# Attention scores of a tile in one batch on TensorE, and a new order of softmax work on the other engines

### Which function is being tuned?

```python
qkv = jnp.clip(jnp.einsum('bsd,ed->bse', hidden_states, w_qkv), -8.0, 8.0)
q, k, v = jnp.split(qkv, 3, axis=-1)
q = _layer_norm(q, q_ln_w, q_ln_b)
k = _layer_norm(k, k_ln_w, k_ln_b)
...
scores = jnp.einsum('bqhd,bkhd->bhqk', q, k) * scale      # 32 heads of 32
scores = jnp.where(causal[None, None], scores + bias[None], -jnp.inf)
probs = jax.nn.softmax(scores, axis=-1)
attn = jnp.einsum('bhqk,bkhd->bqhd', probs, v).reshape(B, S, D)
return jnp.einsum('bsd,ed->bse', attn, w_out)
```

### What was edited?

The scores of tile t-1 are issued in one batch ahead of the V products of tile t, where they stood in eight parts between the first sixteen of them. The first two transposes of probabilities stand together. In the weighing of the values the loops over the sequence and the head pair are exchanged. GpSimd subtracts the maximum of all four groups before it splits the next tile's activations; ScalarE takes the first exponential before its split. VectorE clips both halves of V after all four groups are normalized.

```diff
--- before.py
+++ after.py
@@ -730,30 +730,29 @@
                 pe.wait_ge(act_loaded[0], acts_in(F, 0, 0))
                 lora_u(0, 0)
 
-            def score(t, i, u, step):
-
-                if step >= 8:
-                    return
-                half, chunks = step // 4, (2 * (step % 4), 2 * (step % 4) + 1)
-                if step == 0:
-                    pe.wait_ge(q_loaded, 16 * t + 16)
-                    pe.wait_ge(k_loaded, 16 * t + 16)
-                    if isinstance(t, int) and t == 0:
-                        for w in range(2):
-                            pe.wait_ge(tr_ready[w], uses(V, 0) + 1)
-                    else:
-                        pe.wait_ge(scores_biased, 4 * t + 1)
-                if step == 4 and not (isinstance(t, int) and t == 0):
-                    pe.wait_ge(tr_ready[1 - u], uses(V, i + u) + 1)
-                for c in chunks:
-                    for g in (2 * half, 2 * half + 1):
-                        rows = slice(DH * g, DH * g + DH)
-                        for s in range(2):
-                            last = nc.tensor.matmul(xps[g][s * S:(s + 1) * S, c * S:(c + 1) * S],
-                                                    q_in[rows, c, s * S:(s + 1) * S], k_in[rows, c, s * S:(s + 1) * S],
-                                                    start=True, stop=True)
-                        if c == KC - 1:
-                            last.then_inc(scores_done, 1)
+            def scores_all(t, i, u):
+
+                pe.wait_ge(q_loaded, 16 * t + 16)
+                pe.wait_ge(k_loaded, 16 * t + 16)
+                if isinstance(t, int) and t == 0:
+                    for w in range(2):
+                        pe.wait_ge(tr_ready[w], uses(V, 0) + 1)
+                else:
+                    pe.wait_ge(scores_biased, 4 * t + 1)
+                    for w in range(2):
+                        pe.wait_ge(pT_ready[w], 2 * t + 1)
+                for half in range(2):
+                    if half and not (isinstance(t, int) and t == 0):
+                        pe.wait_ge(tr_ready[1 - u], uses(V, i + u) + 1)
+                    for c in range(KC):
+                        for g in (2 * half, 2 * half + 1):
+                            rows = slice(DH * g, DH * g + DH)
+                            for s in range(2):
+                                last = nc.tensor.matmul(xps[g][s * S:(s + 1) * S, c * S:(c + 1) * S],
+                                                        q_in[rows, c, s * S:(s + 1) * S], k_in[rows, c, s * S:(s + 1) * S],
+                                                        start=True, stop=True)
+                            if c == KC - 1:
+                                last.then_inc(scores_done, 1)
 
             def turn_probs(t, g):
                 pe.wait_ge(probs_ready, 4 * t + g + 1)
@@ -764,9 +763,10 @@
                                                scores[:, h:h + 2, :].rearrange("p h k -> p (h k)"), ident[:, :])
                 last.then_inc(pT_done, 1)
 
-            def turn_early(t, i, u, step):
-                if step in (9, 10):
-                    turn_probs(t, step - 9)
+            def turn_early(t, step):
+                if step == 5:
+                    turn_probs(t, 0)
+                    turn_probs(t, 1)
 
             def products(p, u, c, dst, cols, close, between=nothing):
 
@@ -784,13 +784,16 @@
             def main(p, t, i, u):
                 pe.wait_ge(act_hi_ready[u], uses(p, i) + 1)
                 pe.wait_ge(act_lo_ready[u], uses(p, i) + 1)
+                late = None
+                if p == V and not (isinstance(t, int) and t == 0):
+                    late = (t - 1, i + u - 1, 1 - u)
+                if p == O and isinstance(t, int) and t == 0:
+                    late = (NT - 1, PAIRS - 1, 1)
+                if late:
+                    scores_all(*late)
                 for c in range(2):
                     pe.wait_ge(acc_free[c], NT * p + t + 1)
-                    between = nothing
-                    if p == V and not (isinstance(t, int) and t == 0):
-                        between = partial((score, turn_early)[c], t - 1, i + u - 1, 1 - u)
-                    if p == O and isinstance(t, int) and t == 0:
-                        between = partial((score, turn_early)[c], NT - 1, PAIRS - 1, 1)
+                    between = partial(turn_early, late[0]) if late and c else nothing
                     products(p, u, c, acc[c][:, :], slice(c * 512, (c + 1) * 512), True, between).then_inc(acc_done[c][u], 1)
 
             def main_combine(t, i, u):
@@ -860,9 +863,9 @@
 
                     def weigh_v(g):
                         pe.wait_ge(pT_ready[g % 2], 2 * t + g // 2 + 2)
-                        for n in range(4):
-                            hp = 4 * g + n
-                            for s in range(2):
+                        for s in range(2):
+                            for n in range(4):
+                                hp = 4 * g + n
                                 col = hp // 2 % 4 * P + s * S
                                 last = nc.tensor.matmul(xps[2 + hp // 8][S * (hp % 2):S * (hp % 2) + S, col:col + S],
                                                         v_bd[:, s, hp, :], pT_sb[:, g % 2, n, s * S:(s + 1) * S], start=True, stop=True)
@@ -1001,25 +1004,28 @@
                     act.wait_ge(turned[1 - u], uses(V, i + u) + 1)
                 nc.scalar.activation(pT_sb[:, g % 2, :, :].rearrange("p a n -> p (a n)"), xps[g % 2][:, :], ACT.Copy).then_inc(pT_ready[g % 2], 1)
 
-            def exponentials(t):
-                for g in range(4):
+            def exponentials(t, groups):
+                for g in groups:
                     act.wait_ge(shifted, 4 * t + g + 1)
                     part = scores[:, 8 * g:8 * g + 8, :]
                     nc.scalar.activation(part, part, ACT.Exp).then_inc(exp_ready, 1)
 
             def main(p, t, i, u):
+                late = None
+                if p == V and not (isinstance(t, int) and t == 0):
+                    late = (t - 1, i + u - 1, 1 - u)
+                if p == O and isinstance(t, int) and t == 0:
+                    late = (NT - 1, PAIRS - 1, 1)
+                if late:
+                    exponentials(late[0], (0,))
                 if not (isinstance(t, int) and t == NT - 1):
                     split_act(p, t + 1, i + u, 1 - u)
                 else:
                     split_act(p + 1, 0, 0, 0)
-                if p == V and not (isinstance(t, int) and t == 0):
-                    exponentials(t - 1)
+                if late:
+                    exponentials(late[0], (1, 2, 3))
                     for g in range(2):
-                        copy_probs(t - 1, i + u - 1, 1 - u, g)
-                if p == O and isinstance(t, int) and t == 0:
-                    exponentials(NT - 1)
-                    for g in range(2):
-                        copy_probs(NT - 1, PAIRS - 1, 1, g)
+                        copy_probs(*late, g)
                 if p in (Q, K):
                     act.wait_ge(var_ready, NT * p + t + 1)
                     nc.scalar.activation(std_rstd[:, 0:1], mean_var[:, 1:2], ACT.Sqrt, bias=eps_col[:, 0:1]).then_inc(std_ready, 1)
@@ -1207,9 +1213,9 @@
                 bias_max(t, 2)
                 normalize(t, 1)
                 bias_max(t, 3)
-                clip(0)
                 normalize(t, 2)
                 normalize(t, 3)
+                clip(0)
                 clip(1)
 
             def main(p, t, i, u):
@@ -1418,14 +1424,14 @@
                     nc.gpsimd.tensor_tensor(part, part, smax[:, 8 * g:8 * g + 8].unsqueeze(2).to_broadcast([P, 8, S]), ALU.subtract).then_inc(shifted, 1)
 
             def main(p, t, i, u):
-                if not (isinstance(t, int) and t == NT - 1):
-                    split_act(p, i + u, 1 - u)
-                else:
-                    split_act(p + 1, 0, 0)
                 if p == V and not (isinstance(t, int) and t == 0):
                     shift(t - 1)
                 if p == O and isinstance(t, int) and t == 0:
                     shift(NT - 1)
+                if not (isinstance(t, int) and t == NT - 1):
+                    split_act(p, i + u, 1 - u)
+                else:
+                    split_act(p + 1, 0, 0)
                 if p == Q and isinstance(t, int) and t == NT - 1:
                     build_alibi(0)
                 if p == K and isinstance(t, int):
```

More of the change, by code:

```diff
@@ L1420, in main @@
             def main(p, t, i, u):
+                if p == V and not (isinstance(t, int) and t == 0):
+                    shift(t - 1)
+                if p == O and isinstance(t, int) and t == 0:
+                    shift(NT - 1)
                 if not (isinstance(t, int) and t == NT - 1):
@@ L1424, in main @@
                     split_act(p + 1, 0, 0)
[L1425 to L1428, removed]
                 if p == Q and isinstance(t, int) and t == NT - 1:
```

### Where does the old version spend its time?

The page is one execution under the profiler, slowest core; times in us unless marked ns, Lnnn a source line. Parts: engine busy times, 40 slices in busy tenths (PEclk is TensorE's granted clock), DMA queues, the critical chain, the costliest instruction groups (busy, mean ns, idle before and its releaser), DMA issues.

```text
span 1788.3 us, 32821 instructions
## 1 busy us (share of the span) xinstructions
PE 1719.2 (96%) x11482; PEld 1421.9 (80%) x11483; DVE 787.0 (44%) x1449; ACT 667.7 (37%) x1212; POOL 357.1 (20%) x267
## 2 busy tenths in 40 slices
PE   6998989889999999999999999999999999999999
PEld 5876767667888888887666677788888999999988
DVE  5676666644333333334555556531112332333332
ACT  5675666654333343334444444422222222101010
POOL 0111111012121321232222223321212222111110
PEclk8999999999999999999999999999999999999999
DMA  8674646551232333334333333233435545232331
GB/s 300 241 285 171 228 181 221 199 185 61 104 106 94 106 115 104 110 95 142 106 106 110 112 113 111 96 136 134 164 130 148 121 125 117 79 117 91 104 110 58
DMA packets 154150, 243.04 MB, mean 136 GB/s; under 512 B 84060, under 2 KB 100444, under 8 KB 153572
## 3 DMA queue, kind: packets, MB, share of 16 engines
q1 hardware_dynamic: 144868, 233.75, 40.1%
q10 hardware_dynamic: 9216, 8.39, 1.4%
HBM read 178.90 MB, written 63.20 MB: 135 GB/s over the span
## 4 chain that ended last, share of the span: by engine, by line
PE 72%; issue 12%; DVE 6%; ACT 3%; DMA 3%; POOL 2%; SPq 1%; ACTq 0%; DVEq 0%; POOLq 0%
PE acc L777 43%; PE acc L652 11%; PE wps L777 6%; DVE wc L1127 2%; PE xps L884 2%; DMA la_raw<-in_L_cond_lora_A_w 2%; PE xps L709 2%; POOL nat L1418 2%; PE wps L684 1%; PE xps L627 1%; PE xps L867 1%; DVE c_sum L1155 1%; PE xps L752 1%; DMA wc_raw<-in_L_cond_weight 1%; PE xps L763 1%
## 5 line engine op out<-in xcount | busy, mean ns | idle before, releaser
L777 PE MATMUL acc<-w_hi,act_hi 128*128 128x512 f32 (+1 forms) x1280 | 501.1, 392 | 2.7 <-DVE w_lo L1170 1.8
L777 PE MATMUL acc<-w_lo,act_hi 128*128 128x512 f32 (+1 forms) x1280 | 494.9, 387 | 0.0
L777 PE MATMUL acc<-w_hi,act_lo 128*128 128x512 f32 (+1 forms) x1280 | 494.8, 387 | 0.0
L1388 POOL TENSOR_TENSOR act_lo<-act_raw,act_hi 128x1024 fp32r<-128x1024 f32 x92 | 224.3, 2438 | 970.6 <-ACT act_hi L983 970.6
L777 PEld LDWEIGHTS acc<-w_hi,act_hi 128*128 128x128 f32 x1280 | 240.8, 188 | 49.0 <-issue 3.4
L652 PE MATMUL acc<-wc,x_st 128*128 x1024 | 256.7, 403 | 21.2 <-DVE c_sum L1155 9.7
L777 PEld LDWEIGHTS acc<-w_hi,act_lo 128*128 128x128 f32 x1280 | 240.7, 188 | 43.5
L777 PEld LDWEIGHTS acc<-w_lo,act_hi 128*128 128x128 f32 x1280 | 241.2, 188 | 42.0
L652 PEld LDWEIGHTS acc<-wc,x_st 128*128 128x128 f32 x1024 | 190.0, 191 | 73.6 <-issue 35.9
L1221 DVE TENSOR_SCALAR nat<-acc 128x512 f32<-128x512 f32 x64 | 44.3, 692 | 247.4 <-PE acc L777 247.4
L983 ACT ACTIVATE act_hi<-act_raw 128x1024 fp32r<-128x1024 f32 x92 | 98.7, 1073 | 68.0 <-PE wps L845 67.1
(11 more groups left out here) (145 smaller groups left out, 2312.0 us busy)
## 6 DMA issues: line engine op xcount, KB each, us to landing
wc_raw<-in_L_cond_weight SPq DMA_DIRECT2D x64, 512.0 KB, 6.3
x_tr<-xT_d SPq DMA_DIRECT2D x48, 512.0 KB, 3.3
act_raw<-cT_d SPq DMA_DIRECT2D x48, 512.0 KB, 3.8
gl_st<-g_d SPq DMA_DIRECT2D x64, 136.5 KB, 2.7
x_in<-in_x SPq DMA_DIRECT2D x16, 512.0 KB, 3.7
xT_d<-x_tr SPq DMA_DIRECT2D x16, 512.0 KB, 3.8
cT_d<-cT_sb ACTq DMA_DIRECT2D x64, 128.0 KB, 2.7
w_raw<-in_L_attn_w_qkv SPq DMA_DIRECT2D x16, 512.0 KB
```

The costliest lines, as they stand in the source:

```text
L777: last = nc.tensor.matmul(dst, a[:, u, k, :], w[:, k, cols], start=(k == 0 and n == 0), stop=(close and k == KC - 1 and n == 2))
L1388: nc.gpsimd.tensor_tensor(act_lo[:, u, :, :], act_raw[:, u, :, :], act_hi[:, u, :, :].bitcast(F32), ALU.subtract).then_inc(act_lo_ready[u], 1)
```

### How fast was the old version?

| | before |
|---|---|
| time, median of 3 runs | 1788.19 us (1787.12 to 1790.26) |
| the profiled execution's own time | 1790.05 us |
| its span in the profile | 1788.3 us |
| busy PE (matmuls) | 1719.2 us, 96% |
| busy PEld (weight loads) | 1421.9 us, 80% |
| busy DVE (VectorE) | 787.0 us, 44% |
| busy ACT (ScalarE) | 667.7 us, 37% |
| busy POOL (GpSimd) | 357.1 us, 20% |
| granted TensorE clock, mean | 0.995 of full speed |

### What did the forecast say?

TensorE was taken to set the time in the V phase; savings of 2.1 + 0.3 + 0.2 + 0.1 = 2.7 us a tile, discounted to 2.4, times 16 = 38 us, gave 1750 us (1737 to 1768).

### Faster or slower?

The kernel now needs 2.3% less time.

The changed kernel takes 1748.95 us (median of 4 runs, 1746.1 to 1750.32), the kernel before 1789.22 us in the same session (1787.12 to 1792.74). The ratio is 0.9771, 95% interval 0.975 to 0.9791: 40 us less. The spans of the two profiled executions differ by 1788.3 - 1747.2 = 41.1 us.

What follows compares the result with a forecast made beforehand.

Steps and rivals of the forecast that it cites:

- Scores: V phase: eight parts cost 4.6 us a tile, one batch lasts 2.1 us; saved 1.3 to 2.3 us, 2.1 taken.
- The feared case: Scores batch: short matmuls start 0.034 to 0.042 us apart, 128 take 5.4 us against 4.6; 1795 us; chance of slower 0.05.
- The waits: Before the weighing: copies of turned probabilities come earlier, done before the products end; saved 0.3 us a tile.
- the change is worth what it takes off TensorE's own stream: V phase: TensorE sets the time almost throughout, so whatever leaves its stream counts, sixteen times.
- the sum: Savings per tile: 2.1 + 0.3 + 0.2 + 0.1 = 2.7 us, discounted to 2.4 us.
- The weighing: Weighing of the values: new loop order alternates output halves, 0.0 to 0.15 us less per group, about 0.2 us a tile.
- The joined transposes: First two transposes of probabilities standing together on TensorE: saved 0.1 us a tile.
- The clip at the end: VectorE: moving the clip out of the middle helps the copies come earlier, within the 0.3 us a tile for waits.
- The discount of 0.3 us a tile: Batch's start: new waits while the previous tile's bank is still being copied; lowers 2.7 to 2.4 us a tile.

### Why was the prediction right?

Two terms: "the stage" is the stretch from the first to the last bias addition on the scores, 15 tiles long; a "turned block" is a block of the next phase's weights that TensorE transposes in every second tile.

The forecast was 1750 us (1737 to 1768), the result 1748.95 us. The main cause: TensorE's stream in the V phase became 2.7 us shorter per tile (21.24 to 18.54 us in a tile without a turned block of weights), mostly because the scores are issued in one batch, and this shows in the time only because GpSimd and ScalarE now start the softmax before they split activations. With the batch alone the kernel took 1799.82 us against 1793.24, that is 0.35% more; with the order of the other engines alone 1786.95 us, 0.36% less; with both 2.3% less.

- **Scores, 2.1 us a tile forecast: right.** The forecast took eight parts of 0.39 us and 0.19 us of slower products beside each, 4.6 us in all, and 2.1 us for a batch. The batch lasts 2.41 us from its start to the next product (1077.68 to 1080.09), so 2.2 us are saved. Its 64 instructions per half take 1.16 us, 0.018 us apart where 0.016 was taken. The feared case, long runs that start 0.034 to 0.042 us apart, didn't come. That the cost hangs on the changes between big products and scores was shown by putting the scores back in four parts: the stage grew by 10.7 us, 0.7 us a tile, for three more changes. The Trainium skill, page TensorEngine Tiling (Array Packing), section Key Properties, says "Mode switching requires drain". The traces agree with that so far as 128-row products and 32 x 64 scores are two such modes and a change costs about 0.25 us; no run separates the drain from other causes of that cost.
- **The waits, 0.3 us a tile forecast for the new order: the size stands, the weight of it was missed.** 0.3 us is what the order is worth beside the old position of the scores (alone it brought 6.3 us, 0.4 a tile). But the step "the change is worth what it takes off TensorE's own stream" held only thanks to the new order. In the kernel before, the chain spread of V, high part, GpSimd's split of 2.38 us, subtraction, exponential, VectorE's work on the later groups, fourth subtraction and exponential, copy reached the weighing 17.25 us into the tile, while TensorE's stream reached it a few tenths of a microsecond earlier (0.22 us idle). Two bounds of almost one length: shortening the one alone buys nothing. With the batch alone TensorE waited 36.6 us in the V phase instead of 4.4, and two tiles at full clock took 43.79 us instead of 43.77. With the whole change except the order on GpSimd and ScalarE the kernel took 1808.61 us, 0.82% above before. So the order is worth 0.36% by itself and about 3% beside the batch (1.0082 to 0.9771); some of these 3% is the price of asking for the transposed probabilities earlier in that program, since from the batch alone (1.0035) to the change it is 2.6%. GpSimd's and ScalarE's orders were never put back one by one. The forecast counted the order as a small term of a sum, where it is a condition of the large one; it came out right because both parts are in the change. To this extent the close number is luck: nothing in the sum said that the 2.1 us would have been lost without the new order.
- **The weighing, 0.2 us a tile forecast: about right.** Sixteen instructions took 0.66 us in the old loop order and 0.61 in the new, four times a tile; the stage is 1.9 us longer with the old order put back (0.13 us a tile). The times, 1751.14 us with it back, can't confirm it.
- **The joined transposes, 0.1 us a tile forecast: smaller.** Two groups of four took 0.44 and 0.45 us apart and take 0.87 us together in the chains of waits, 0.02 us less. They were not put back alone.
- **The clip at the end: nothing.** Put back in the middle, the kernel took 1747.02 us and the stage 295.3 us instead of 295.2. It never stood in front of the fourth exponential.
- **The discount of 0.3 us a tile for new waits at the batch was too much.** The second half of the batch waits for the copy of the previous tile's output, but only about 0.1 us (1.16 + 1.16 us of work in 2.41). Without the discount the sum is 2.7 us a tile, and this is what the tile without a turned block shows; over the 15 tiles of the stage it is 42.4 / 15 = 2.8 us.

### What carries over to other kernels?

Before a term is taken off the busiest engine, trace the longest chain of the other engines to the same wait and write down how much later it would end if the engine were faster; an engine that is 96% busy can still be held by a second bound of almost the same length. Work that a following tile needs (a split of its activations) belongs behind the work that the present tile waits for, even on engines that are 20 to 40% busy. Gather small matmuls of another tile shape in one run instead of weaving them in: by four parts instead of one stretch each change cost about 0.25 us here, by eight parts 0.33 us; what in the change costs this, the tile shape or something else, is open.

### What did the runs show of the hardware that was not expected?

A short wait can cost twice. With the batch alone TensorE waited 2.46 us for a copy, and then the granted clock read 0.50 (1.2 GHz) for 2.5 us at least: the weighing took 5.20 us instead of 3.99. It doesn't follow every such wait: in that trace the clock fell at six of eight waits of some 2.5 us. Two tiles without a fall took 43.79 us, as before the change (43.77), and the next two, with one fall, 45.18 us. This is why a kernel with a shorter stream and the same chain ended 0.35% above before and not at it. With the whole change except the order on GpSimd and ScalarE, products started 0.42 us apart at 0.50 and 0.23 us apart at 1.00. The Trainium skill, page TensorE: Matmul & The Clock Gate, section Wait — 56ns, not 53.3ns?, gives 426.7 ns and 215.7 ns for 512 columns at the two levels; the first agrees with the trace, the second is somewhat below the 0.23 us that these products take, and no run here shows why.
